# Attention stage: residual added by an accumulating transfer, the subtraction on GpSimd, reciprocals of two tiles together, mixing two steps behind the projection

### What is the reference?

```python
V = x                                        # x: layernormed rows
K = jnp.exp(_linear(x, Wk1, bk1))
K_cum = jnp.cumsum(K, axis=1) + 1e-06
S = jnp.cumsum(K * V, axis=1) / K_cum
Q = jax.nn.sigmoid(_linear(x, Wq1, bq1))
O_ar = S * Q
E = jnp.concatenate([zero, V[:, 1:, :] - O_ar[:, :-1, :]], axis=1)
qk2_in = jnp.concatenate([zero, x[:, :-1, :]], axis=1)
K2 = _ma_k_activation(_linear(qk2_in, Wk2, bk2))
S2 = jnp.cumsum(K2 * E, axis=1)
Q2 = _ma_q_activation(Q)
Q2 = jnp.concatenate([zero, Q2[:, :-1, :]], axis=1)
O_ma = S2 * Q2
return _linear(O_ar + O_ma, Wproj, bproj)    # the caller adds it to the residual
```

### Which lines change?

The `x2s` tensor goes: the output projection is copied from PSUM by ScalarE, and a transfer issued by GpSimd adds it in memory onto the rows of `x1s`, which the last stage then reads. So the loads of residual rows (`resid2`) and the addition on VectorE are gone. The subtraction that forms `E` moves from VectorE to GpSimd. The Ln and Exp of the reciprocal are issued for two tiles together at the end of every odd step. Mixing is two steps behind the projection, the sums of the present step stand on VectorE between the two halves of a mix, and the buffers `kb`, `kv`, `kk` and `tqa` are four each in place of three.

```diff
-    x2_hbm = nc.dram_tensor("x2s", [L, D], F32, kind="Internal")
...
-    KB_ = [at(f"kb{i}", [128, AT], F32, O_H + i * 2048) for i in range(3)]
-    KV = [at(f"kv{i}", [128, AT], F32, O_H + 6144 + i * 2048) for i in range(3)]
-    K2 = [at(f"kk{i}", [128, AT], F32, O_H + 12288 + i * 2048) for i in range(3)]
+    O_4TH = O_XR + 16640
+    KB_ = [at(f"kb{i}", [128, AT], F32, a) for i, a in enumerate([O_H + 2048 * k for k in range(3)] + [O_4TH])]
+    KV = [at(f"kv{i}", [128, AT], F32, a)
+          for i, a in enumerate([O_H + 6144 + 2048 * k for k in range(3)] + [O_4TH + 2048])]
+    K2 = [at(f"kk{i}", [128, AT], F32, a)
+          for i, a in enumerate([O_H + 12288 + 2048 * k for k in range(3)] + [O_4TH + 4096])]
...
-    TQ = [at(f"tqa{i}", [128, AT + 1], F32, O_XR + i * 2080) for i in range(3)]
+    TQ = [at(f"tqa{i}", [128, AT + 1], F32, O_XR + i * 2080) for i in range(4)]
...
     def evac_proj(c, dc, toks):
         s = c * 8 + dc
-        r, b = s % 3, s % 2
+        r, b = s % 4, s % 2
...
         tq_ = S.did(se.activation(out=TQ[r][:, 1:AT + 1], in_=bank(2 + b), func=AF.Tanh, scale=0.5,
                                   bias=bsb[:, dc:dc + 1]))
         free[2 + b] = [tq_]
-        G.need(tq_, tc)
-        tqn = G.did(ge.tensor_copy(out=tqc[:, dc:dc + 1], in_=TQ[r][:, AT:AT + 1]))
-        state["tqc", dc] = tqn
         S.need(toks[2], k2_free[r])
         t2 = S.did(se.activation(out=K2[r][:, :], in_=bank(4 + b), func=AF.Tanh, scale=0.5 * K2SCALE,
                                  bias=bsb[:, 16 + dc:17 + dc]))
         free[4 + b] = [t2]
-        state["tq", s] = [tq_, tc, tqn]
+        state["tq", s] = [tq_, tc]
         state["k2", s] = t2
         state["k", s] = tk
 
+    def keep_q(c, dc):
+
+        s = c * 8 + dc
+        G.need(state["tq", s])
+        tqn = G.did(ge.tensor_copy(out=tqc[:, dc:dc + 1], in_=TQ[s % 4][:, AT:AT + 1]))
+        state["tqc", dc] = tqn
+        state["tq", s].append(tqn)
+
     def sums(c, dc):
         s = c * 8 + dc
-        r = s % 3
+        r = s % 4
         vi = s % 12
         V.need(state["k", s], vb_tok[c, dc], kv_free[r])
         t = V.did(ve.tensor_tensor(out=KV[r][:, :], in0=KB_[r][:, :], in1=VB[vi][:, :], op=ALU.mult))
-        yield
         V.need(state.get(("kcc", dc)))
         tk = V.did(ve.tensor_tensor_scan(out=KB_[r][:, :], data0=KB_[r][:, :], data1=KB_[r][:, :],
                                          initial=kcc[:, dc:dc + 1], op0=ALU.add, op1=ALU.bypass))
         G.need(tk)
         tkc = G.did(ge.tensor_copy(out=kcc[:, dc:dc + 1], in_=KB_[r][:, AT - 1:AT]))
         state["kcc", dc] = tkc
-        yield
...
         tv = V.did(ve.tensor_tensor_scan(out=KV[r][:, :], data0=KV[r][:, :], data1=KV[r][:, :],
                                          initial=kvc[:, dc:dc + 1], op0=ALU.add, op1=ALU.bypass))
@@ -1043,11 +1048,10 @@
         tvc = G.did(ge.tensor_copy(out=kvc[:, dc:dc + 1], in_=KV[r][:, AT - 1:AT]))
         state["kvc", dc] = tvc
         state["sums", s] = (tk, tkc, tv, tvc)
-        yield
 
     def recip(c, dc):
         s = c * 8 + dc
-        r = s % 3
+        r = s % 4
         tk, tkc, tv, tvc = state["sums", s]
         S.need(tk, tkc)
         t = S.did(se.activation(out=KB_[r][:, :], in_=KB_[r][:, :], func=AF.Ln, scale=2.0, bias=c_2eps))
...
     def mix(c, dc):
         s = c * 8 + dc
-        r, e, vi = s % 3, s % 2, s % 12
+        r, q, e, vi = s % 4, s % 3, s % 2, s % 12
         tk, tkc, tv, tvc = state["sums", s]
         V.need(state["rk", s], tv, tvc)
         t = V.did(ve.tensor_tensor(out=KV[r][:, :], in0=KV[r][:, :], in1=KB_[r][:, :], op=ALU.mult))
         kb_free[r] = t
-        G.need(oa_free[r], state.get(("oac", dc)))
-        toc = G.did(ge.tensor_copy(out=OA[r][:, 0:1], in_=oac[:, dc:dc + 1]))
-        yield
-        V.need(t, state["tq", s], oa_free[r])
-        to = V.did(ve.scalar_tensor_tensor(out=OA[r][:, 1:AT + 1], in0=TQ[r][:, 1:AT + 1], scalar=1.0,
+        G.need(oa_free[q], state.get(("oac", dc)))
+        toc = G.did(ge.tensor_copy(out=OA[q][:, 0:1], in_=oac[:, dc:dc + 1]))
+        V.need(t, state["tq", s], oa_free[q])
+        to = V.did(ve.scalar_tensor_tensor(out=OA[q][:, 1:AT + 1], in0=TQ[r][:, 1:AT + 1], scalar=1.0,
                                            in1=KV[r][:, :], op0=ALU.add, op1=ALU.mult))
         kv_free[r] = [to, tvc]
-        G.need(to, toc)
-        ton = G.did(ge.tensor_copy(out=oac[:, dc:dc + 1], in_=OA[r][:, AT:AT + 1]))
-        state["oac", dc] = ton
-        yield
-        V.need(to, toc, eb_free[e])
-        t = V.did(ve.tensor_tensor(out=EB[e][:, :], in0=VB[vi][:, :], in1=OA[r][:, 0:AT], op=ALU.subtract))
+        G.need(to, toc, eb_free[e], vb_tok[c, dc])
+        t = G.did(ge.tensor_tensor(out=EB[e][:, :], in0=VB[vi][:, :], in1=OA[q][:, 0:AT], op=ALU.subtract))
         vb_free[vi] = t
         if c == 0:
-            V.need(t)
-            t = V.did(ve.memset(EB[e][:, 0:1], 0.0))
+            G.need(t)
+            t = G.did(ge.memset(EB[e][:, 0:1], 0.0))
+        ton = G.did(ge.tensor_copy(out=oac[:, dc:dc + 1], in_=OA[q][:, AT:AT + 1]))
+        state["oac", dc] = ton
         yield
         V.need(t, state["k2", s])
         t = V.did(ve.scalar_tensor_tensor(out=K2[r][:, :], in0=K2[r][:, :], scalar=1.0, in1=EB[e][:, :],
                                           op0=ALU.add, op1=ALU.mult))
-        yield
         V.need(t, state.get(("s2c", dc)))
         t = V.did(ve.tensor_tensor_scan(out=K2[r][:, :], data0=K2[r][:, :], data1=K2[r][:, :],
                                         initial=s2c[:, dc:dc + 1], op0=ALU.add, op1=ALU.bypass))
         G.need(t)
         tsc = G.did(ge.tensor_copy(out=s2c[:, dc:dc + 1], in_=K2[r][:, AT - 1:AT]))
         state["s2c", dc] = tsc
-        yield
         V.need(t)
         t = V.did(ve.scalar_tensor_tensor(out=EB[e][:, :], in0=TQ[r][:, 0:AT], scalar=1.0, in1=K2[r][:, :],
                                           op0=ALU.add, op1=ALU.mult))
         k2_free[r] = [t, tsc]
         tq_free[r] = [t, state["tq", s][2]]
-        yield
         V.need(t, ob_free[c % 2])
         t = V.did(ve.scalar_tensor_tensor(out=OB[c % 2][:, dc, :], in0=EB[e][:, :], scalar=K2SCALE / 4.0,
-                                          in1=OA[r][:, 1:AT + 1], op0=ALU.mult, op1=ALU.add))
+                                          in1=OA[q][:, 1:AT + 1], op0=ALU.mult, op1=ALU.add))
         eb_free[e] = t
-        oa_free[r] = [t, ton]
+        oa_free[q] = [t, ton]
         ob_tok[c, dc] = t
-        yield
-
-    def resid2(c, t4):
-        ti = 4 * c + t4
-        xr2_tok[c, t4] = dma(SP, d_res[t4 % 2], XR[t4 % 2][:, :], x1_hbm.ap()[ti * 128:(ti + 1) * 128, :],
-                             xr2_free[t4 % 2])
 
...
     def out_evac(c, u, t, b):
+
         t4, hf = divmod(u, 2)
         ti = 4 * c + t4
-        sl = XR[t4 % 2][:, hf * 512:(hf + 1) * 512]
-        V.need(t, xr2_tok[c, t4])
-        t = V.did(ve.tensor_tensor(out=sl, in0=bank(b), in1=sl, op=ALU.add))
+        S.need(t, xr2_free[t4 % 2] if hf == 0 else None)
+        t = S.did(se.copy(out=XR[t4 % 2][:, hf * 512:(hf + 1) * 512], in_=bank(b)))
         free[b] = [t]
         if hf == 1:
-            xr2_free[t4 % 2] = dma(SP, d_st[t4 % 2], x2_hbm.ap()[ti * 128:(ti + 1) * 128, :],
-                                   XR[t4 % 2][:, :], t)
+            G.need(t)
+            ge.dma_start(out=x1_hbm.ap()[ti * 128:(ti + 1) * 128, :], in_=XR[t4 % 2][:, :],
+                         accum_op=ALU.add).then_inc(d_acc[t4 % 2].h, 16)
+            d_acc[t4 % 2].n += 16
+            xr2_free[t4 % 2] = (d_acc[t4 % 2], d_acc[t4 % 2].n)
             st_tok["x2s", ti] = xr2_free[t4 % 2]
...
             pj = project(c, dc)
             pj_end = PE.now()
-        un = None
-        if units and s >= units[0][2]:
-            un = units.pop(0)
-            if un[1] % 2 == 0:
-                resid2(un[0], un[1] // 2)
-            tw = out_proj(un[0], un[1], 7)
+        due = []
+        while units and s >= units[0][2] and len(due) < (1 if live else 8):
+            due.append(units.pop(0))
+        if live:
+            evac_proj(c, dc, pj)
+        for un in due:
+            out_evac(*un[:2], out_proj(*un[:2], 7), 7)
...
-        mg, sg = iter(()), iter(())
-        if s > 0:
-            recip(*divmod(s - 1, 8))
-            mg = mix(*divmod(s - 1, 8))
-        if live:
-            evac_proj(c, dc, pj)
-            sg = sums(c, dc)
-        next(mg, None)
-        next(sg, None)
-        next(mg, None)
-        next(sg, None)
-        next(mg, None)
-        if un is not None:
-            out_evac(un[0], un[1], tw, 7)
-        next(mg, None)
-        next(sg, None)
-        for _ in mg:
-            pass
-        if s > 0 and (s - 1) % 8 == 7 and s - 1 < NA * 8 - 1:
-            units += [((s - 1) // 8, u, s + 1) for u in range(8)]
+
+        todo = [m for m in ((s - 2,) if live else (s - 2, s - 1)) if m >= 0]
+        for m in todo:
+            mg = mix(*divmod(m, 8))
+            next(mg)
```

(46 more changed lines are left out.)

### Where does the old version spend its time?

One profiled execution on the slowest core, in us unless ns is written; L12 is line 12 of the kernel. 1 busy time (PEld: TensorE's weight loads), 2 busy tenths in 40 slices (PEclk: granted clock), 3 DMA queues, 4 the chain that ended last, 5 costly groups with the idle time before them and its releaser, 6 DMA issues.

```text
span 3628.1 us, 58749 instructions; the slowest of 8 cores (3590.8 to 3628.1 us)
## 1 busy us (share of the span) xinstructions
PE 3303.2 (91%) x23558; PEld 2301.6 (63%) x23558; DVE 2488.6 (69%) x4638; ACT 1768.6 (49%) x2462; POOL 255.3 (7%) x466
## 2 busy tenths in 40 slices
PE   0378999999999999988899987999999999999998
PEld 0265777777777777743343434777777777777775
DVE  2677777776666766559998895766666666666664
ACT  4674444444444444448887763444444444444442
POOL 0000000000000000014443431000000000000000
PEclk9999999999999999999998898999999999999999
DMA  7863321111111111441232234301100011111100
GB/s 207 253 207 121 136 98 36 36 36 36 36 36 36 42 36 36 94 99 53 82 104 74 78 93 123 93 36 42 36 36 36 36 36 36 41 57 38 36 24 36
DMA packets 82462, 254.41 MB, mean 70 GB/s; under 512 B 9233, under 2 KB 13329, under 8 KB 81682
## 3 DMA queue, kind: packets, MB, share of 16 engines
q1 hardware_dynamic: 74624, 241.20, 20.5%
q0 software_dynamic: 4160, 8.39, 1.5%
q10 hardware_dynamic: 3410, 1.07, 0.1%
HBM read 196.10 MB, written 62.91 MB: 71 GB/s over the span
## 4 chain that ended last, share of the span: by engine, by line
PE 77%; DVE 11%; ACT 6%; DMA 3%; issue 2%; SPq 2%; POOL 0%; DVEq 0%; POOLq 0%; ACTq 0%
PE ps L623 24%; PE ps L504 22%; PE ps L496 21%; PE ps L995 5%; PE ps L1118 2%; SPq L116 2%; DMA stg<-wut 1%; PE ps L444 1%; DVE hring L531 1%; DVE kv L1040 1%; DVE xr L635 1%; PE ps L962 1%; DVE kk L1087 1%; DVE stg L354 1%; ACT xnt L971 1%
## 5 line engine op out<-in xcount | busy, mean ns | idle before, releaser
L496 PE MATMUL ps<-aq,wg 128*128 128x256 bf16 x8192 | 987.9, 274 | 21.1 <-DVE wu L359 11.2
L504 PE MATMUL ps<-aq,wu 128*128 128x256 bf16 x8192 | 980.8, 273 | 8.9 <-DVE hring L531 8.9
L623 PE MATMUL ps<-wd,hring 128*128 128x512 fp8e4 x4096 | 954.8, 381 | 21.4 <-ACT hring L600 10.5
L496 PEld LDWEIGHTS ps<-aq,wg 128*128 128x128 fp8e4 x8192 | 802.4, 98 | 187.2 <-issue 28.2
L504 PEld LDWEIGHTS ps<-aq,wu 128*128 128x128 fp8e4 x8192 | 802.1, 98 | 106.9 <-issue 12.6
L525 ACT ACTIVATE pp<-pp 128x512 f32<-128x512 f32 x512 | 321.9, 629 | 920.0 <-DVE pp L518 918.6
L518 DVE TENSOR_TENSOR pp<-ps,cgb 128x512 f32<-128x512 f32 x512 | 351.9, 687 | 604.6 <-PE ps L496 602.6
L623 PEld LDWEIGHTS ps<-wd,hring 128*128 128x128 bf16 x4096 | 401.4, 98 | 426.1 <-issue 30.7
L535 ACT ACTIVATE pp<-hring 128x512 f32<-128x512 f32 x512 | 322.3, 629 | 283.2 <-DVE hring L531 283.2
L531 DVE TENSOR_TENSOR hring<-ps,pp 128x512 f32<-128x512 f32 x512 | 351.6, 687 | 156.9 <-PE ps L504 116.8
L600 ACT CAST hring<-tq 128x512 bf16<-128x512 int32 x512 | 311.0, 618 | 157.3 <-DVE tq L590 157.3
(11 more groups left out here) (136 smaller groups left out, 2499.6 us busy)
## 6 DMA issues: line engine op xcount, KB each, us to landing
stg<-wut SPq DMA_DIRECT2D x20, 1024.0 KB, 15.2
stg<-wgt SPq DMA_DIRECT2D x16, 1024.0 KB, 19.0
stg<-wdt SPq DMA_DIRECT2D x16, 1024.0 KB, 7.5
xr<-x SPq DMA_DIRECT2D x32, 512.0 KB, 8.2
x1s<-xr SPq DMA_DIRECT2D x32, 512.0 KB, 3.0
xt<-x1s SPq DMA_DIRECT2D x32, 512.0 KB, 7.0
xrb<-x1s SPq DMA_DIRECT2D x32, 512.0 KB, 4.9
x2s<-xrb SPq DMA_DIRECT2D x32, 512.0 KB, 3.5
```

The costliest lines, as they stand in the source:

```text
L496: last = te.matmul(out=ps[:, g_bank[k], t2 * CT:(t2 + 1) * CT], lhsT=WG[:, ic, i0:i0 + 128], rhs=aq[c % 2][:, ic, :], start=(ic == 0), sto ...
L504: last = te.matmul(out=ps[:, u_bank[k], t2 * CT:(t2 + 1) * CT], lhsT=WU[:, ic, i0:i0 + 128], rhs=aq[c % 2][:, ic, :], start=(ic == 0), sto ...
L623: last = te.matmul(out=bank(4 + hf), lhsT=hq[sl][:, i2, t2 * 128:(t2 + 1) * 128], rhs=WD[:, 2 * pr + i2, hf * 512:(hf + 1) * 512], start=( ...
```

### How fast was the old version?

| | us |
|---|---|
| time before, median of 3 runs | 3840.21 |
| lowest and highest of them | 3613.22, 3916.81 |
| the profiled execution, its own time | 3629.3 |
| span of its slowest core (the profile below) | 3628.1 |
| spans of the 8 cores in it | 3590.8 to 3628.1 |
| TensorE busy over the span | 3303.2 (91%) |
| VectorE busy over the span | 2488.6 (69%) |
| ScalarE busy over the span | 1768.6 (49%) |
| GpSimd busy over the span | 255.3 (7%) |

### What was predicted before the run?

VectorE was taken to set the attention stage's pace, with TensorE close behind, its idle time bounding the gain at about 63 us. The terms summed to 25 to 40 us less than 3613.22: 3583 us, range 3535 to 3650.

### Did it help?

The edit cost 1.1% of the run time.

The changed kernel is slower: the ratio to the kernel before is 1.0111, with a 95% interval of 1.0077 to 1.0145. Its fastest execution took 3641.26 us, against 3607.35 us for the fastest of the kernel before; its median of 6 is 3650.14 us. (Some executions of either kernel run at a lower clock on one die; the ratio leaves them out.)

The account below looks back on a forecast made before the run.

Parts of the forecast that it names:

- VectorE is relieved of the subtraction and the residual addition: Attention stage: VectorE loses the subtraction, 0.66 us, and a residual addition estimated as long, 1.3 us of an 8.6 us step.
- Table loads fall to half: ScalarE: table loads, 1.283 us each and one per reciprocal, halve, more than paying for the copy out of PSUM.
- The idle time before the transposes will be halved: TensorE, attention stage: of about 68 us idle before transposes in 64 steps, mostly behind ScalarE's copies, half was expected to stay.
- Little is won where the granted clock is 0.79: Where the clock is 0.79, TensorE is busy for 46.23 of 50 us, so little was expected to be gained.
- The strongest way to slower: GpSimd's subtraction waits for all VectorE's sums, then VectorE for it: 1.2 us more per step, about 3690 us.

### Why was the prediction wrong?

The prediction was 3583 us, 25 to 40 us less than before, within a range of 3535 to 3650 us, and 0.66 for no change beyond 2%. The change made the kernel slower by 1.11%, some 40 us. The move is within 2%, but in the other direction. The step that failed is the one from work to time: that what is taken off VectorE, which set the pace, comes back as a shorter step. In its place the runs showed new waits in every other step, and steps without a wait that were no shorter than before (mostly 8.67 us against 8.61).

**The main cause of the loss is where the accumulating transfer is issued.** In every other step the issue stood in GpSimd's order ahead of the edge copy and the subtraction of a tile projected two steps earlier, and it waited for the present step's output projection to be copied out of PSUM. In one such step the product that the subtraction reads was ready at 1758.66 us, and GpSimd started the subtraction at 1764.12. In all VectorE stood 58.7 us in 42 steps for it. With the issue moved to the end of the step, and nothing else changed, that wait was 0.0 and the ratio fell from 1.0111 to 1.0035. With a plain store from SyncE in its place, which leaves out the attention stage's residual, it was 1.0039. With the subtraction put back on VectorE and the issue left in its place it rose to 1.0181, for the same wait stood before the edge copy's reader. The Trainium skill's page "DMA: Bandwidth & Descriptors" (§ Anatomy of one DMA — SWDGE (gpsimd) path) says that a transfer's semaphore wait happens on the issuing sequencer before dispatch. The trace agrees: GpSimd stood for 102.3 us before 20 issues.

**The second cause is the pair of reciprocals at the end of an odd step.** With the issue late and the subtraction on VectorE the kernel was still at 1.0033, and VectorE waited 39.1 us in 43 steps for reciprocals that stood behind the copies of the output unit and of the transposes on ScalarE. Taken one by one at the head of the step, they brought that wait to 0.0 and the ratio to 0.9990. Whether the pairing or the place does it is open: a pair placed ahead of those copies gave 1.0152, as TensorE then waited 55.9 us for the copies, and a pair at the head of the next step was not run. In the changed kernel this cost was hidden behind the wait for GpSimd: its wait for the reciprocals was 0.0, and with the issue moved 24.6 us of it came up.

Point by point:

- *VectorE is relieved of the subtraction and the residual addition, 1.3 us of a step of 8.6.* True as work: VectorE was busy 337.3 us of 400 after the change (core 3) and 385.2 before (core 5), though over fewer steps. The size was a little high, since operations overlap: by their starts the two took 0.59 us each before, 1.18 together. False as a gain: this is the step that failed. The prediction took the work away and left all else as it was. The 1.40 us per step that VectorE waited for the subtraction is by itself as much as the change freed. And where it waited for nothing, a step still mostly took 8.67 us, for the scan beside the subtraction took 2.29 us in place of 1.28.
- *Table loads fall to half, which more than pays for the copy out of PSUM.* The count was right: 20 at the reciprocals in 42 steps, where each step had one, and ScalarE was busy 277.6 us of 400 after (core 3) and 329.5 before (core 5). It bought nothing that shows in the time. The run with the single reciprocals loaded 45 times in 45 steps and was faster than the one with pairs by 0.43 points.
- *The idle time before the transposes will be halved.* It was not: 41.7 us before 168 transposes (core 3), against 36.4 us before 192 in the kernel before (core 5). The prediction's own figures did not agree either: it put 68 us of idle time before the transposes into a stage for which it had 63 us of idle time in all.
- *Little is won where the granted clock is 0.79.* That clock belonged to the core that was shown and its neighbour: from 1700 to 2100 us cores 0 and 1 had 0.91, and the other six 0.98 or 0.99. So the term says little about the ratio.
- *The strongest way to slower: GpSimd gets at its data only where VectorE pauses, so that the subtraction waits for all the sums; 3690 us.* The contention is there, but it went the other way: a subtraction that started first took 1.52 us, against 1.26 while VectorE stood, and VectorE's scan beside it took 2.29 us in place of 1.28. That is 0.51 us per step in the mean. With the issue late it is more: the scan and the product ahead of it are stretched by 0.97 us per step together (1.90 and 1.03 us in the mean, against 1.28 and 0.68), more than the 0.69 us of the subtraction itself. A step without a wait then mostly takes 8.67 us, against 8.45 with the subtraction on VectorE. In the whole time this does not show: the ratios are 1.0035 and 1.0033. It fits that VectorE, held up itself, then waited less for the reciprocals (24.6 us against 39.1). The Trainium skill's page "SBUF — State Buffer" (§ Who interferes with whom) says that a VectorE instruction with two SBUF inputs contends with a GpSimd instruction that reads SBUF, and that the order of issue decides who blocks. The trace agrees for this scan: it started 0.31 us after the subtraction and ended 1.08 us after the subtraction had, of the 1.28 us that it takes alone.

Why the kernel with the late issue, the subtraction on VectorE and single reciprocals is only level with the one before is read from rows alone, and no run took it apart. There VectorE has ten operations per step where it had eleven, but a step without transposes takes 8.45 us instead of 8.61, 0.16 less for an operation that took 0.60 from its start to the next. In the kernel before (core 5), each operation mostly followed one of another tile and started 0.60 us after it:

```profile
1760.71 0.68 DVE L1062 TENSOR_TENSOR kv<-kv,kb 128x512 f32<-128x512 f32 x1
1761.31 0.68 DVE L1030 TENSOR_TENSOR kv<-kb,vb 128x512 f32<-128x512 f32 x1
1761.91 0.68 DVE L1068 SCALAR_TENSOR_TENSOR oa<-tqa,kv 128x512 f32<-128x512 f32 x1
1762.51 1.27 DVE L1033 TENSOR_TENSOR_SCAN kb<-kb,sm 128x512 f32<-128x512 f32 x1
```

With the late issue and the subtraction on VectorE (core 3) the operations of one tile follow each other, and such an operation starts 0.70 to 0.80 us after the one whose output it reads:

```profile
1805.87 0.68 DVE L1066 TENSOR_TENSOR kv<-kv,kb 128x512 f32<-128x512 f32 x1
1806.59 0.69 DVE L1071 SCALAR_TENSOR_TENSOR oa<-tqa,kv 128x512 f32<-128x512 f32 x1
1807.39 0.69 DVE L1075 TENSOR_TENSOR eb<-vb,oa 128x512 f32<-128x512 f32 x1
1808.00 0.69 DVE L1037 TENSOR_TENSOR kv<-kb,vb 128x512 f32<-128x512 f32 x1
```

So it seems that the interleaving of two tiles, which the change gave up, had hidden that latency. In the steps with transposes the single reciprocals cost something too: VectorE waited 18.3 us before 44 products for the eviction that stands behind the reciprocal, and a step there took up to 10.85 us in the middle chunks (core 3), against 9.95 before (core 5). Also not run: the changed kernel with the late issue and single reciprocals, but the subtraction still on GpSimd.

### What carries over to other kernels?

Before a transfer is put on a compute engine's queue, ask what it waits for and what stands behind it in that order: an issue that waits for this step's last result belongs behind everything that is ready, at the end of the step. Grouping operations to save table loads moves the first of them later; check who reads it, since a saved 1.28 us on an engine with idle time is worth less than a wait on the one that sets the pace. A sum of removed operations is an upper bound; the gain is what is left when the waits of the new order are written down engine by engine.

### What did the runs show of the hardware beyond that?

In one place of each chunk TensorE ran at the lower clock after it had waited. In the run with the late issue and the subtraction on VectorE (core 3), TensorE waited twice for the transposes' copies, 1.31 and 1.25 us, and then eight matmuls took 3.33 us where eight of the same shape took 1.91 a few microseconds later:

```profile
1738.09 0.63 PE L964 MATMUL ps<-ident,xt 128*128 128x128 f32 x4 [1.31 <-ACT xnt L973]
1739.97 3.33 PE L997 MATMUL ps<-xnt,wgb 128*128 128x512 bf16 x8 [1.25 <-ACT xnt L973]
1743.10 2.19 PE L997 MATMUL ps<-xnt,wub 128*128 128x512 bf16 x8
1745.13 1.91 PE L997 MATMUL ps<-xnt,wgb 128*128 128x512 bf16 x8
```

The granted clock was 1.00 (2.4 GHz) from 1734 to 1738 us and 0.54 in the mean from 1740 to 1743 us, so most of that stretch was at the lower level of 1.2 GHz. In the four chunks that follow, the eight matmuls at this place took 3.30 to 3.31 us.

The two waits alone do not explain it. In the kernel before (core 5) they were as long, 1.26 and 1.25 us, and the eight matmuls behind them took 1.91 us, at a granted clock of 1.00 from 1739.5 to 1742.5 us:

```profile
1737.61 0.63 PE L962 MATMUL ps<-ident,xt 128*128 128x128 f32 x4 [1.26 <-ACT xnt L971]
1739.49 1.91 PE L995 MATMUL ps<-xnt,wgb 128*128 128x512 bf16 x8 [1.25 <-ACT xnt L971]
```

What made the difference is open. From 1700 to 2100 us the mean granted clock was 0.99 in the kernel before (core 5) and, on core 3, 0.96 in the changed kernel, 0.95 with the late issue and the subtraction on VectorE, and 0.98 with single reciprocals besides. The wait before the transposes was 36.4, 41.7, 40.5 and 34.7 us in these four, so the lower clock went roughly with the longer waits; no run shows which is the cause.
